# One stage of a decoder kernel: queries made in one go, two sequences mixed in turn, two scalings moved to ScalarE

## The chip, the cores and the metric

The kernel runs as one program on all 8 cores of one Trainium2 chip, with no communication between them. The metric is the device time of the slowest core in microseconds (us); lower is better. Engines: TensorE (PE, with its weight loads shown as PEld), VectorE (DVE), ScalarE (ACT), GpSimd (POOL), and SyncE (SP), which here issues DMAs only.

## The reference

A four-layer decoder for 32 sequences of 56 tokens of width 128, each with a context of 1500 tokens of width 96. The change touches one sublayer, the cross attention of layer 0:

```python
x1 = layernorm(modality1, ln1_g, ln1_b)      # modality1: normalized x, [32, 56, 128]
x2 = layernorm(modality2, ln2_g, ln2_b)      # modality2: context, [32, 1500, 96]
q = x1 @ Wq + bq
k = x2 @ Wk + bk
v = x2 @ Wv + bv
scores = jnp.einsum('bqe,bke->bqk', q, k) * scaling
attn = jax.nn.softmax(scores, axis=-1)
ctx = jnp.einsum('bqk,bke->bqe', attn, v)
return ctx @ Wo + bo                          # added to x
```

## The kernel before

Every core computes this sublayer for all 32 sequences. The weights are folded first (stage x0_weights): `wqk` [128, 96] holds Wq Wk^T with gains, `q_row` [1, 96] the queries' bias, `wvo` [97, 128] holds Wv Wo. So a query has 96 elements and is scored against the raw context, and the mix is taken over normalized context tokens. All is fp32; a matmul of fp32 shows as two load and two matmul records.

The stage itself (`normed_attend`, traced lines 2210 to 2471) works on one sequence m at a time. Its 1500 context tokens lie as LC = 12 chunks of LP = 125. For each m:

- SyncE loads `raw` (tokens, ring of 4) and `kT` (tokens transposed, ring of 4), 0.57 MB each.
- VectorE: `mean` sums each token (L2435) and scales the sum by -1/96 (L2438); `deviation` sums the squares (L2457) and scales them (L2460); `scale_scores` evicts the scores from PSUM times 1/std (L2419, two halves); `take_max` (L2428), `query_max` (L2445), `shift` (L2451); `normalize_mix` divides by the sum of the exponentials (L2408, L2410); `add` adds the projected output of two sequences to x (L2467).
- GpSimd: `centre` (L2342), `factors` (power -1/2, L2356), `normal` (L2361), `diagonal` (L2349).
- ScalarE: `take_squares` (L2376), `exponentials` (L2397), `keep_queries` (L2392), `keep_mix` (L2385, L2386).
- TensorE: `queries` (L2276 and a bias matmul L2277), `scores` (L2288: 12 matmuls, stationary 96x125 keys, moving 96x56 queries, in two halves over a PSUM ring of 3 banks), `turn_top` (L2296), `minus_max` (L2300), `mix` (L2311: 12 matmuls, stationary 125x56 exponentials, moving 125x97 tokens), `turn_mix` (L2318) and `project` (L2328, L2329), the last two once for every pair.

The order on each engine is written out by hand: `over_steps((ahead, work), ...)` runs over steps n and does for each work its sequence n + ahead, in the order listed. TensorE's order is turn_top(n), minus_max(n-1), turn_mix(n-4), scores(n+2), queries(n+3), mix(n-2), project(n-5). All engines issue in that order and wait on semaphores. The even sequence of a pair is mixed into PSUM partitions 0-55, the odd one into 64-119 (`rows_of`), in two banks. Rings that matter: scores buffer `sc` SCORES = 4 deep, tokens `tok` TOK = 8 deep.

## Time and profile before

| | us |
|---|---|
| median of 3 runs | 2664.69 |
| lowest, highest | 2657.65, 2671.33 |
| span of the profiled execution, slowest core (core 6) | 2642.5 |
| span of its fastest core (core 3) | 2598.5 |
| TensorE busy in core 6's span | 2087.8 (79%) |
| VectorE / ScalarE / GpSimd busy | 1704.3 / 994.6 / 821.5 |
| the changed stage on core 6, first score to last add | 397.8 to 718.1 |

The profile gives the profiled execution's span from its first to its last instruction and no separate time for it; the median of the timed runs is 22.2 us above the span of core 6. Busy time is summed over records; TensorE's matmuls are pipelined, so start-to-start distances are the better measure of what a matmul costs. The granted clock stands as a share of 2.4 GHz: 1.00 is 2.4 and 0.50 is 1.2 GHz.

### The profile page before, as it was taken

What the parts mean: (1) busy time and instruction counts of PE and PEld (TensorE: products, weight loads), DVE (VectorE), ACT (ScalarE), POOL (GpSimd) and SP (SyncE); (2) the same over time, 40 slices, a digit from 0 to 9 for tenths busy, and PEclk for the clock granted to TensorE, in tenths of its full rate; (3) what the DMA queues carried; (4) which work ended last, traced back from release to release, by engine and by line L of the source; (5) the groups of instructions that cost most, each with busy time, mean ns of one, the idle gap of its engine ahead of it and who ended that gap; (6) DMA issues with size and microseconds to landing.
All of it is one profiled execution on the core that took longest, in us unless ns stands there. A gap on an engine that the chain in (4) does not pass through costs nothing. (4 is left out here: it accounts for less than half of the span.)

```text
span 2642.5 us, 29826 instructions; the slowest of 8 cores (2598.5 to 2642.5 us)
## 1 busy us (share of the span) xinstructions
PE 2087.8 (79%) x10586; PEld 1573.5 (60%) x10586; DVE 1704.3 (64%) x2289; ACT 994.6 (38%) x1756; POOL 821.5 (31%) x734
## 2 busy tenths in 40 slices
PE   5999919999889997768889889889857645425777
PEld 4888819898777776755555555555525624415534
DVE  3555538877536665658988989989851359643661
ACT  2333312222167762335545545545512213112431
POOL 2370037766377763212222222222210103101210
PEclk9999955656689998869999999999976866566786
DMA  1000025433010000011111111111110020001200
GB/s 48 1 1 1 1 69 161 122 112 106 9 41 25 9 5 1 15 53 53 47 42 53 47 41 53 48 41 53 36 49 20 7 70 18 0 10 20 69 2 11
DMA packets 51285, 103.86 MB, mean 39 GB/s; under 512 B 13426, under 2 KB 32142, under 8 KB 51136
## 3 DMA queue, kind: packets, MB, share of 16 engines
q1 hardware_dynamic: 39482, 95.57, 12.2%
q10 hardware_dynamic: 11658, 6.39, 1.0%
q8 instruction: 86, 1.41, 0.2%
q14 instruction: 59, 0.48, 0.1%
HBM read 101.81 MB, written 0.14 MB: 39 GB/s over the span
## 5 line engine op out<-in xcount | busy, mean ns | idle before, releaser
L1862 PE MATMUL ps<-x_sc,x_tok 125*97 125x448 f32 x864 | 398.8, 595 | 0.0
L2029 DVE TENSOR_REDUCE x_top<-x_sc 125x448 f32<-125x1792 f32 x108 | 353.7, 3300 | 18.6 <-ACT x_sc L1977 18.0
L1982 ACT ACTIVATE x_sc<-x_sc 125x896 f32<-125x896 f32 x216 | 205.6, 952 | 357.6 <-DVE x_sc L2049 353.9
L2049 DVE TENSOR_TENSOR x_sc<-x_sc,ps 125x896 f32<-125x896 f32 x216 | 218.7, 1081 | 85.3 <-PE ps L1849 85.3
L1862 PEld LDWEIGHTS ps<-x_sc,x_tok 125*97 125x97 f32 x864 | 150.3, 183 | 150.0 <-issue 144.7
L1977 ACT COPY x_sc<-ps 125x448 f32<-125x448 f32 x432 | 212.3, 535 | 61.7 <-PE ps L1836 51.1
L1834 PE MATMUL ps<-x_q_high,x_k_high 96*125 96x448 f32 x432 | 182.0, 421 | 8.6 <-DVE x_q_low L2024 2.5
L1359 POOL TENSOR_TENSOR f_h_low<-f_h,f_h_high 128x448 fp32r<-128x448 f32 x128 | 155.2, 1225 | 60.0 <-ACT f_h_high L1391 58.0
L1932 POOL TENSOR_TENSOR x_diag<-ident,x_negmax 112x448 fp32r<-112x448 f32 x36 | 33.6, 932 | 425.6 <-DVE x_negmax L2041 425.6
L209 POOL TENSOR_SCALAR stat<-stat 112x4 f32<-112x4 f32 (+1 forms) x42 | 8.0, 191 | 500.4 <-DVE stat L194 415.1
L1836 PE MATMUL ps<-x_q_high,x_k_low 96*125 96x448 f32 x432 | 163.3, 378 | 0.0
L1835 PE MATMUL ps<-x_q_low,x_k_high 96*125 96x448 f32 x432 | 163.2, 378 | 0.0
L372 ACT ACTIVATE a_expo<-a_expo 112x448 f32<-112x448 f32 x112 | 64.6, 577 | 255.5 <-DVE a_expo L394 255.5
L2288 PE MATMUL ps<-x_qT,x_kT 96*125 96x56 f32 x768 | 131.1, 349 | 27.6 <-DMA x_kT<-in_ctxT 27.2
L250 PE MATMUL ps<-ident,xn 112*128 112x112 f32 x108 | 27.8, 407 | 153.8 <-DVE xn L197 153.8
L2288 PEld LDWEIGHTS ps<-x_qT,x_kT 96*125 96x125 f32 x768 | 128.1, 265 | 29.3 <-issue 27.4
L1923 POOL TENSOR_TENSOR x_k_low<-x_kT,x_k_high 96x1500 fp32r<-96x1500 f32 x36 | 121.2, 3368 | 16.1 <-ACT x_k_high L1973 16.1
L1842 PE MATMUL ps<-ident,x_top 125*112 125x125 f32 x144 | 31.1, 356 | 119.9 <-DVE x_top L2037 119.9
L1455 DVE TENSOR_TENSOR f_h<-f_h,ps 128x448 f32<-128x448 f32 x128 | 78.9, 617 | 70.8 <-ACT f_h L1382 70.8
L389 DVE TENSOR_REDUCE a_negmax<-ps 112x4 f32<-112x448 f32 x112 | 69.8, 623 | 83.4 <-PE ps L336 83.2
L2057 DVE RECIPROCAL x_inverse<-ps 1x448 f32<-1x448 f32 x36 | 106.7, 2964 | 18.9 <-PE ps L1862 17.8
L2311 PE MATMUL ps<-x_tok,x_sc 125*56 125x97 f32 x768 | 117.5, 341 | 1.0 <-ACT x_oT L2386 1.0
(499 smaller groups left out, 4757.1 us busy)
## 6 DMA issues: line engine op xcount, KB each, us to landing
x_kT<-in_ctxT SPq DMA_DIRECT2D x68, 562.5 KB, 8.7
x_tok<-in_ctx SPq DMA_DIRECT2D x36, 568.4 KB
x_raw<-in_ctx SPq DMA_DIRECT2D x32, 568.4 KB
f_w<-in_L_ffn_ew SPq DMA_DIRECT2D x12, 256.0 KB
f_raw<-in_L_ffn_WfcT SPq DMA_DIRECT2D x10, 256.0 KB
f_raw<-in_L_ffn_WprojT SPq DMA_DIRECT2D x10, 256.0 KB
x_top_tok<-in_ctx SPq DMA_DIRECT2D x4, 568.4 KB
x_top_kT<-in_ctxT SPq DMA_DIRECT2D x4, 562.5 KB
```

The lines of the kernel that those rows point to most:

```text
L1359: nc.gpsimd.tensor_tensor(h_low[:, u % RING, :], h[:, u % RING, :], h_high[:, u % RING, :], ALU.subtract).then_inc(s["low_pool"], 1)
L1834: nc.tensor.matmul(out, k_high[:, n % 2, c, :], queries_of(q_high, n), start=True, stop=False)
L1835: nc.tensor.matmul(out, k_high[:, n % 2, c, :], queries_of(q_low, n), start=False, stop=False)
L1836: nc.tensor.matmul(out, k_low[:, n % 2, c, :], queries_of(q_high, n), start=False, stop=True)\
L1862: last = nc.tensor.matmul(g.ps[0:DC + 1, 3 + 2 * (n % 2), 0:R], tok[:, n % CONTEXTS, c, :], sc[:, n % 2, c, :], start=(c == 0), stop=(c == ...
L1923: nc.gpsimd.tensor_tensor(k_low[:, n % 2, :, :], kT[:, n % 2, :, :], k_high[:, n % 2, :, :], ALU.subtract).then_inc(s["k_low"], 1)
L1977: nc.scalar.copy(sc[:, n % 2, c, :], g.ps[0:LP, c % RING, 0:R]).then_inc(s["copied"], 1)
L1982: nc.scalar.activation(part, part, ACT.Exp).then_inc(s["probs"], 1)
L2029: nc.vector.tensor_reduce(top[:, j, :], sc[:, n % 2, j * CP:(j + 1) * CP, :].rearrange("p c r -> p r c"), AX_X, ALU.max).then_inc(s["part_ ...
L2049: nc.vector.tensor_tensor(part, part, under(g.ps[0:LP, 4, 0:R], CE), ALU.add).then_inc(s["shifted"], 1)
L2288: last = nc.tensor.matmul(raw_scores(2 * m + h)[:, c * R:(c + 1) * R], kT[:, m % KEYS, h * HALF + c, :], qT[:, m % 2, :], start=True, stop ...
L2311: last = nc.tensor.matmul(mix_of(m), sc[:, m % SCORES, c, :], tok[:, m % TOK, c, :], start=(c == 0), stop=(c == LC - 1))
```

## The change

1. *Queries.* `queries` and `keep_queries` leave the loop. Ahead of it TensorE makes the queries of all 32 sequences in four matmuls (stationary `wqk`, moving a block of 448 columns of `xnT`), and VectorE and ScalarE evict two blocks each, adding the bias as a column (`q_col` instead of `q_row`). `qT` is now the whole-kernel tile `workT`.
2. *Mix.* `mix` does nothing for the even sequence of a pair and both for the odd one, chunk by chunk in turn: even into partitions 0-55, odd into 64-119. `SCORES` goes from 4 to 6 and `TOK` from 8 to 10; `normalize_mix`, `turn_mix`, `project` and `add` move one step back, and the turned mix shares a bank with the projection, with a wait on `added`.
3. *Scalings.* The scaling of the sum by -1/96 and of the squares by 1/96 (with epsilon) move from VectorE to ScalarE (`mean`, `spread`), each behind a semaphore. VectorE's order changes: `add` and `mean` now come first in a step.

```diff
         (bo[:], row(w["L0_xattn_bo"]))], twice=True)
-    wqk, wvo, q_row = sb("x0_wqk", [D, DC]), sb("x0_wvo", [DC + 1, D]), sb("x0_q_row", [1, DC])
+    wqk, wvo, q_col = sb("x0_wqk", [D, DC]), sb("x0_wvo", [DC + 1, D]), sb("x0_q_col", [DC, 1])
     key_mean = sb("x0_key_mean", [D, 1])
...
             pe.wait_ge(s["mixed_kept"], 1)
-            nc.tensor.matmul(g.ps[0:1, 3, 0:DC], bq[:], wkT[:], start=True, stop=False)
-            nc.tensor.matmul(g.ps[0:1, 3, 0:DC], b1[:], wqk[:], start=False, stop=True).then_inc(s["mixed"], 1)
+            nc.tensor.matmul(g.ps[0:DC, 3, 0:1], wkT[:], bq[:], start=True, stop=False)
+            nc.tensor.matmul(g.ps[0:DC, 3, 0:1], wqk[:], b1[:], start=False, stop=True).then_inc(s["mixed"], 1)
...
             dve.wait_ge(s["mixed"], 3)
-            link(nc.vector.tensor_copy(q_row[:], g.ps[0:1, 3, 0:DC]))
+            link(nc.vector.tensor_copy(q_col[:], g.ps[0:DC, 3, 0:1]))
             link(nc.vector.tensor_scalar(wqk[:], wqk[:], g1[:, 0:1], None, ALU.mult))
             link(nc.vector.tensor_copy(wvo[:], g.ps[0:DC + 1, 2, 0:D]))
-    normed_attend(nc, g, sb, wqk, q_row, wvo, bo)
-RAW, TOK, KEYS, SCORES, RING = 4, 8, 4, 4, 3
+    normed_attend(nc, g, sb, wqk, q_col, wvo, bo)
+RAW, TOK, KEYS, SCORES, RING = 4, 10, 4, 6, 3
 SECOND = 64
...
-def normed_attend(nc, g, sb, wqk, q_row, wvo, bo):
+def normed_attend(nc, g, sb, wqk, q_col, wvo, bo):
...
     raw, tok = sb("x0_raw", [LP, RAW, LC, DC + 1]), sb("x0_tok", [LP, TOK, LC, DC + 1])
-    kT, qT = sb("x0_kT", [DC, KEYS, LC, LP]), sb("x0_qT", [DC, 2, R])
+    kT, qT = sb("x0_kT", [DC, KEYS, LC, LP]), g.workT
     sc = sb("x0_sc", [LP, SCORES, LC, R])
...
     variance, rstd = sb("x0_variance", [LP, 2, LC]), sb("x0_rstd", [LP, 4, LC])
-    half = sb("x0_half", [LP, LC])
+    half, eps = sb("x0_half", [LP, LC]), sb("x0_eps", [LP, 1])
     top, negmax, diag = sb("x0_top", [LP, 2, R]), sb("x0_negmax", [R, 2, 1]), sb("x0_diag", [R, 2, 1, R])
...
     mix_of = lambda m: g.ps[rows_of(m), RING + m % 2, 0:DC + 1]
-    turned_mix = g.ps[0:DC + 1, RING + 1, 128:128 + TURN]
+    turned_mix = g.ps[0:DC + 1, RING + 4, 128:128 + TURN]
     turned_top = lambda m: g.ps[0:R, RING + 2 + m % 2, 0:LP]
     shifts = lambda m: g.ps[0:LP, RING + 2 + m % 2, LP:LP + R]
-    queries_of = lambda m: g.ps[0:DC, RING + 4, 0:R]
-    projection = g.ps[0:P, RING + 4, R:R + D]
+    made_queries = lambda b: g.ps[0:DC, b, 0:g.W]
+    projection = g.ps[0:P, RING + 4, 0:D]
...
-        for n in range(-6, g.B + 7):
+        for n in range(-6, g.B + 8):
             for ahead, work in works:
...
         def _(pe):
-            def queries(m):
-                if m:
-                    pe.wait_ge(s["q_kept"], m)
-                if m >= 8 + TB:
-                    pe.wait_ge(s["added"], (m - 8) // TB)
-                nc.tensor.matmul(queries_of(m), wqk[:], g.sequence_of(g.xnT, m), start=True, stop=False)
-                nc.tensor.matmul(queries_of(m), q_row[:], g.ones[0:1, 0:R], start=False, stop=True)\
-                    .then_inc(s["q"], 1)
             def scores(m):
-                pe.wait_ge(s["q_kept"], m + 1)
+                pe.wait_ge(s["q_kept"], g.NB)
                 pe.wait_ge(s[f"keys_{m % KEYS}"], 16 * (m // KEYS) + 16)
...
                         last = nc.tensor.matmul(raw_scores(2 * m + h)[:, c * R:(c + 1) * R], kT[:, m % KEYS, h * HALF + c, :],
-                                                qT[:, m % 2, :], start=True, stop=True)
+                                                g.sequence_of(qT, m)[0:DC, :], start=True, stop=True)
                     last.then_inc(s["scores"], 1)
...
             def mix(m):
+                if m % TB != TB - 1:
+                    return
                 pe.wait_ge(s["normal"], m + 1)
                 pe.wait_ge(s["probs"], m + 1)
-                if m >= 2:
+                if m >= TB + 1:
                     pe.wait_ge(s["normal_o"], m - 1)
-                if m >= TB + 1 and m % TB == TB - 1:
-                    pe.wait_ge(s["o_kept"], m // TB)
                 for c in range(LC):
-                    last = nc.tensor.matmul(mix_of(m), sc[:, m % SCORES, c, :], tok[:, m % TOK, c, :],
-                                            start=(c == 0), stop=(c == LC - 1))
-                last.then_inc(s["mixed"], 1)
+                    for n in (m - 1, m):
+                        last = nc.tensor.matmul(mix_of(n), sc[:, n % SCORES, c, :], tok[:, n % TOK, c, :],
+                                                start=(c == 0), stop=(c == LC - 1))
+                        if c == LC - 1:
+                            last.then_inc(s["mixed"], 1)
...
                     pe.wait_ge(s["normal_o"], m + 1)
+                    if m >= TB:
+                        pe.wait_ge(s["added"], m // TB)
                     nc.tensor.transpose(turned_mix, on[:, m // TB % 2, :], g.ident[0:TURN, 0:TURN])\
...
                     pe.wait_ge(s["o_kept"], t + 1)
-                    pe.wait_ge(s["q_kept"], min(m + 9, g.B))
                     if t:
...
-            pe.wait_ge(s["set"], 3)
-            over_steps((0, turn_top), (-1, minus_max), (-4, turn_mix), (2, scores), (3, queries), (-2, mix),
-                       (-5, project))
+            for b in range(g.NB):
+                nc.tensor.matmul(made_queries(b), wqk[:], g.block_of(g.xnT, b), start=True, stop=True)\
+                    .then_inc(s["q"], 1)
+            pe.wait_ge(s["set"], 4)
+            over_steps((0, turn_top), (-1, minus_max), (-5, turn_mix), (2, scores), (-2, mix), (-6, project))
...
             link(nc.gpsimd.memset(half[:], -0.5))
+            link(nc.gpsimd.memset(eps[:], EPS))
             over_steps((2, factors), (5, centre), (0, diagonal), (1, normal))
...
-            def keep_queries(m):
-                act.wait_ge(s["q"], m + 1)
+            def mean(m):
+                act.wait_ge(s["total"], m + 1)
                 if m >= 2:
-                    act.wait_ge(s["scores"], 2 * (m - 1))
-                nc.scalar.copy(qT[:, m % 2, :], queries_of(m)).then_inc(s["q_kept"], 1)
+                    act.wait_ge(s["centred"], m - 1)
+                nc.scalar.mul(minus_mean[:, m % 2, :], total[:, m % 2, :], -1.0 / DC).then_inc(s["mean"], 1)
+            def spread(m):
+                act.wait_ge(s["square_sum"], m + 1)
+                if m >= 2:
+                    act.wait_ge(s["rstd"], m - 1)
+                nc.scalar.activation(variance[:, m % 2, :], squares[:, m % 2, :], ACT.Identity, bias=eps[:, 0:1],
+                                     scale=1.0 / DC).then_inc(s["variance"], 1)
...
-            over_steps((-4, keep_mix), (4, take_squares), (-1, exponentials), (3, keep_queries))
+            act.wait_ge(s["set"], 4)
+            for b in range(0, g.NB, 2):
+                act.wait_ge(s["q"], b + 1)
+                nc.scalar.activation(g.block_of(qT, b)[0:DC, :], made_queries(b), ACT.Identity, bias=q_col[:, 0:1])\
+                    .then_inc(s["q_kept"], 1)
+            over_steps((6, mean), (-5, keep_mix), (4, take_squares), (3, spread), (-1, exponentials))
...
                 if m >= 2:
-                    dve.wait_ge(s["centred"], m - 1)
+                    dve.wait_ge(s["mean"], m - 1)
                 nc.vector.tensor_reduce(total[:, m % 2, :], raw[:, m % RAW, :, 0:DC], AX_X, ALU.add)\
                     .then_inc(s["total"], 1)
-                dve.wait_ge(s["total"], m + 1)
-                nc.vector.tensor_scalar(minus_mean[:, m % 2, :], total[:, m % 2, :], -1.0 / DC, None, ALU.mult)\
-                    .then_inc(s["mean"], 1)
...
                 if m >= 2:
-                    dve.wait_ge(s["rstd"], m - 1)
+                    dve.wait_ge(s["variance"], m - 1)
                 nc.vector.tensor_reduce(squares[:, m % 2, :], square[:, m % 2, :, :], AX_X, ALU.add)\
                     .then_inc(s["square_sum"], 1)
-                dve.wait_ge(s["square_sum"], m + 1)
-                nc.vector.tensor_scalar(variance[:, m % 2, :], squares[:, m % 2, :], 1.0 / DC, EPS, ALU.mult, ALU.add)\
-                    .then_inc(s["variance"], 1)
...
-            over_steps((1, scale_scores), (1, take_max), (-3, normalize_mix), (-1, shift), (0, query_max), (-6, add),
-                       (6, mean), (3, deviation))
+            for b in range(1, g.NB, 2):
+                dve.wait_ge(s["q"], b + 1)
+                nc.vector.tensor_scalar(g.block_of(qT, b)[0:DC, :], made_queries(b), q_col[:, 0:1], None, ALU.add)\
+                    .then_inc(s["q_kept"], 1)
+            over_steps((-7, add), (6, mean), (1, scale_scores), (1, take_max), (-4, normalize_mix), (-1, shift),
+                       (0, query_max), (3, deviation))
...
```

## Rows read from the trace of the kernel before

**Rows 1.** The list of cores (span, mean granted clock)

```profile
core 3: 2598.5 us, clock 0.831
core 6: 2642.5 us, clock 0.816
```

**Rows 2.** VectorE's add to x (L2467), core 6, then core 3

```profile
L2467 DVE TENSOR_TENSOR x<-x,ps x16: 266/268/289, 474.0 to 718.1; 112x128 f32<-112x128 f32 x16
...
L2467 DVE TENSOR_TENSOR x<-x,ps x16: 266/270/290, 468.8 to 674.1; 112x128 f32<-112x128 f32 x16
```

**Rows 3.** Waits of core 6, 390 to 725 us (total, times, longest)

```profile
DVE x_sc L2419 <- PE ps L2311: 64.6, 26, 7.7
...
PE ps L2288 <- DMA x_kT<-in_ctxT: 27.2, 1, 27.2
```

**Rows 4.** Windows: busy by engine, PEclk, DMA, GB/s; one pair core 6, three core 3

```profile
541.00:561.50 20.50, 20.50 (x117) 18.80 (x117) 15.26 (x24) 4.14 (x8) 13.36 (x9) 0.58 0.37 114
...
541.60:592.90 51.30, 48.93 (x348) 44.65 (x347) 47.80 (x70) 13.25 (x25) 40.13 (x25) 0.77 0.45 137
```

**Rows 5.** Windows of core 6 by clock

```profile
539.90:543.20 3.30, 3.30 (x30) 3.00 (x28) 2.78 (x5) 0.00 (x0) 2.11 (x1) 1.00 0.03 12
543.20:560.20 17.00, 17.00 (x88) 15.61 (x88) 12.51 (x19) 4.14 (x8) 11.28 (x7) 0.50 0.43 133
```

**Rows 6.** Timeline of TensorE, core 6, 1.2 GHz (start, us)

```profile
544.50 4.13 PE L2311 MATMUL ps<-x_tok,x_sc 125*56 125x97 f32 x24
548.55 0.77 PE L2328 MATMUL ps<-x_bo,ones 1*112 1x128 f32 x2
...
549.81 0.41 PE L2296 MATMUL ps<-ident,x_top 125*56 125x125 f32 x1
550.15 0.67 PE L2300 MATMUL ps<-x_diag,ones 56*125 56x56 f32 x2
550.75 0.52 PE L2318 MATMUL ps<-ident,x_on 120*97 120x120 f32 x1
551.06 5.14 PE L2288 MATMUL ps<-x_qT,x_kT 96*125 96x56 f32 x24
556.00 0.53 PE L2276 MATMUL ps<-xnT,x_wqk 128*96 128x56 f32 x2
...
556.95 3.81 PE L2311 MATMUL ps<-x_tok,x_sc 125*56 125x97 f32 x24
```

**Rows 7.** Timeline of TensorE at 2.4 GHz, core 3, then core 6

```profile
576.06 0.29 PE L2296 MATMUL ps<-ident,x_top 125*56 125x125 f32 x1
576.28 0.42 PE L2300 MATMUL ps<-x_diag,ones 56*125 56x56 f32 x2
576.63 2.83 PE L2288 MATMUL ps<-x_qT,x_kT 96*125 96x56 f32 x24
579.29 0.39 PE L2276 MATMUL ps<-xnT,x_wqk 128*96 128x56 f32 x2
...
700.85 2.23 PE L2311 MATMUL ps<-x_tok,x_sc 125*56 125x97 f32 x24
```

**Rows 8.** Timeline of core 6: the first raw tokens are summed

```profile
375.89 1.35 DVE L2435 TENSOR_REDUCE x_total<-x_raw 125x12 f32<-125x1152 f32 x1 [8.16 <-DMA x_raw<-in_ctx]
```

**Rows 9.** VectorE's two scalings, core 6 (ns min/median/max)

```profile
L2438 DVE TENSOR_SCALAR x_minus_mean<-x_total x32: 172/1158/2287, 377.3 to 652.8; 125x12 f32<-125x12 f32 x32
...
L2460 DVE TENSOR_SCALAR x_variance<-x_squares x32: 172/173/1161, 393.8 to 685.6; 125x12 f32<-125x12 f32 x32
```

**Rows 10.** Timeline of TensorE, core 6, two other stages at 2.4 GHz

```profile
201.30 1.03 PE L336 MATMUL ps<-a_kT,a_qT 64*112 64x112 f32 x8
...
2369.58 0.70 PE L1651 MATMUL ps<-f_w,f_hT 64*112 64x128 f32 x8
```

**Rows 11.** Weight loads of scores and mix, core 6 (ns min/median/max)

```profile
L2288 PEld LDWEIGHTS ps<-x_qT,x_kT x768: 183/330/337, 397.8 to 695.8; 96*125 96x125 f32 x192
...
L2311 PEld LDWEIGHTS ps<-x_tok,x_sc x768: 126/216/218, 430.6 to 715.5; 125*56 125x56 f32 x192
```

## The prediction

> **What bounds the kernel now.** I read the list of cores first [rows 1]: core 6 is the slowest, 2642.5 us, and core 3 the fastest, 2598.5 us. The profile has no time of its own beyond the span; the median of the runs is 2664.7 us, 22.2 us above the span of core 6, and I carry these 22.2 us over unchanged. The only stage that the change touches is the second half of x0. On core 6 scoring starts when the first keys land, after 27.2 us of idle TensorE [rows 3], at 397.8 us, and the last add to x is at 718.1 us; on core 3 the last add is at 674.1 us [rows 2]. So the 44 us between these two cores are all made here, and the slowest core is the one to be costed.
>
> The windows of one pair of sequences show the bound [rows 4]; their busy times stand in the order TensorE, its loads, VectorE, ScalarE, GpSimd. On core 6 a pair takes 20.5 us and TensorE is busy for 20.50 of them, VectorE for 15.3, GpSimd for 13.4, ScalarE for 4.1. The 64.6 us in which VectorE waits for the mix [rows 3] are TensorE's lateness seen from the other side. The mean clock is 0.58: 1.2 GHz for 17 us and 2.4 GHz for about F = 2 x (0.58 - 0.50) x 20.5 = 3.3 us; the two levels stand next to each other in [rows 5]. Core 3 runs the same program at 17.1 us a pair (51.3 us for three) at a mean clock of 0.77, which makes F = 2 x 0.27 x 17.1 = 9.2 us. There TensorE is 95% and VectorE 93% busy.
>
> The order of TensorE on core 6 [rows 6] gives the cost of each piece at 1.2 GHz, start to start: mix 4.05 us (544.50 to 548.55), projection 1.26, transposed maxima 0.34, spread of the maxima 0.60, turn of the output 0.31, scores 4.94 (551.06 to 556.00), queries 0.95. A pair has two of each but one projection and one turn: 2 x (4.05 + 0.34 + 0.60 + 4.94 + 0.95) + 1.57 = 23.3 us. At 2.4 GHz [rows 7]: maxima 0.22, spread 0.35, scores 2.66, mix 2.2; for queries, projection and turn I take half of the slow value. That is 2 x (2.2 + 0.22 + 0.35 + 2.66 + 0.48) + 0.79 = 12.6 us. A pair with F us at full clock then takes F + (1 - F/12.6) x 23.3. With F = 3.3 that is 20.5 us, as measured; with 9.2 it is 15.5, and core 3, partly held by VectorE, takes 17.1. So the formula holds where TensorE is the bound.
>
> **The change part by part.** *Queries.* Two matmuls per sequence go from the loop: 2 x 0.95 = 1.9 us a pair at 1.2 GHz. In their place stand four wide ones ahead of the loop. A mix record of 97 columns takes 4.05/24 = 169 ns, 1.74 ns a column, so 448 columns in two records take 1.6 us and four such matmuls 6.2 us. They start with the stage, in place of the first small ones, and lie inside the 27.2 us in which TensorE waits for keys; the four evictions (two on VectorE, two on ScalarE, each about 0.6 us) come out about when the first raw tokens do, at 375.9 [rows 8]. Cost nothing; without that cover it would be 7 us. No DMA is moved ahead of another. The loop also loses the waits between queries, their copy and the scores.
>
> *Mean and variance scaled on ScalarE.* VectorE loses two tiny instructions per sequence, but the first takes 1.16 us in the median and 0.17 at least [rows 9]: it stands still while GpSimd works. VectorE gets back about 1.3 us per sequence. On the slowest core VectorE is not the bound, so this earns nothing there directly; it lowers the floor. After it, VectorE has 15.3 - 2 x 1.3 = 12.7 us of work a pair and GpSimd still 13.4 [rows 4]. With handovers I take 14 us a pair as the floor. ScalarE takes two instructions of about 0.2 us per sequence onto its 4.1 of 20.5 us. Behind ScalarE's new wait for the sum of squares stands the exponential; it comes out within a VectorE step of 6.5 us while the mix that wants it is a whole step later, so I cost it at nothing. If it were late, it would cost up to the 1.3 us of one reduction per pair.
>
> *Deeper rings, and the mix once per pair.* The scores buffer goes from 4 to 6 and tokens from 8 to 10, since the mix of the even sequence now waits for the odd one. VectorE's scaling then waits for a mix at least a step older than now, so its 64.6 us of waiting go; TensorE is always full, so this by itself moves nothing. The last pair is mixed one step later: 1 or 2 us at the end.
>
> *The mix itself* is the large term. The trace has no two matmuls in different column halves in turn, so I bound it. From above: no overlap, 2 x 4.05 = 8.1 us a pair, as now. From below: full overlap of the streams, 4.05 us. The nearest row is another stage where two matmuls in rows 0-63 are followed by two in rows 64-127: eight records of 128 columns in 0.70 us, against 1.03 us for eight of 112 columns that stay in one half [rows 10]. Halves of the array do work at once there. What remains serial is loading: a load of 125 columns takes 330 ns and one of 56 takes 216 at 1.2 GHz [rows 11], so 1.65 ns a column, 92 ns for 56 and 48 x 92 = 4.4 us a pair. The same 1.65 x 125 = 206 ns is just the pace of the scores (4.94/24), which supports it. I take 4.4 us at 1.2 GHz and 2.2 at 2.4.
>
> The Trainium skill, TensorEngine Tiling (Array Packing), Key Properties, says that tiles run loads and matmuls in parallel; the row above agrees for row halves, and no row here shows column halves. By TensorE: Matmul & The Clock Gate, Measured speedup vs the span model, three column tiles gave 2.38x; by that the pair's mix would be about 8.1/2 = 4.1 us rather than 4.4.
>
> **The sum.** After the change a pair has at 1.2 GHz 2 x (4.94 + 0.34 + 0.60) + 1.57 + 4.4 = 17.7 us of TensorE work, and at 2.4 GHz 2 x (2.66 + 0.22 + 0.35) + 0.79 + 2.2 = 9.5 us. What F will be is the real choice. Now the clock rises near the end of a mix burst and falls during scores: of the two bursts of a pair, one is followed by 2.4 GHz on core 6, and more than one on core 3 (F 3.3 and 9.2). After the change there is one burst of 4.4 us, about as long as one now. I take half of 3.3, 1.7 us a pair: 1.7 + (1 - 1.7/9.5) x 17.7 = 16.2 us. The gain is 4.3 us a pair. Over 15 pairs (320 us of stage are 15.6 pairs; the first is set by the ramp of the loads) that is 64 us, less 2 for the tail: 62. Predicted: 2664.7 - 62 = 2603 us.
>
> Without any full clock (F = 0) a pair takes 17.7 and the gain is 42 us, 2625. With F = 3.3 it is 14.9 and the gain 84, 2583. At the floor of 14 it is 2572 with the ramp and tail. The likeliest case's own range is 2583 to 2625.
>
> **Rivals.** *A, clock wins big:* the denser mix keeps the clock up on all cores and VectorE and GpSimd become the bound: 14 to 14.9 us a pair, 2568 to 2583. For it: core 3 keeps 0.77 with the same instructions. Against: core 6 does not, and the time is the slowest core's. Chance 0.2.
>
> *B, no overlap:* the halves don't run together. TensorE has 17.7 + 3.7 = 21.4 us slow and 11.6 fast. The burst is then 8.1 us long, so a stretch of full clock is near certain: F = 3.3 gives 18.6 us, a gain of 27, 2638; F = 6.6 gives 15.8, 2596. For it: no row of column halves. Chance 0.17, mostly at 2638.
>
> *C, slower:* in turn, each load must wait for the stream ahead of it. Then a record costs 92 + 169 = 261 ns slow, 12.5 us a pair. The slow pair is 17.7 - 4.4 + 12.5 = 25.8, the fast one 13.6; with F = 3.3, 22.8 us, 35 us slower, 2700. It decides against the change as long as F stays under 6 us a pair. Against it: loads overlap streams in the same rows now (a load of 216 ns and a stream fit in 169 ns start to start). The Trainium skill speaks for it: TensorE: Matmul & The Clock Gate, Part 3, The mechanism, says that loads overlap matmuls in flight only when the row group differs, and both halves use all rows; the trace of before does not agree, with its 169 ns. Chance 0.05.
>
> *D, nothing:* a wait that I miss (raw loads behind VectorE's new first wait, the exponential) eats the gain: 2664. Chance 0.05.
>
> **How the numbers follow.** Mine 0.53, A 0.20, B 0.17, C 0.05, D 0.05. The range 2568 to 2642 holds mine, A and B. 0.5% is 13 us, about what a measurement of this kernel can tell. Faster: mine, A and B, less a little for B's end, 0.88. Same 0.06, slower 0.06.
>
> **What would show it.** The window of a pair at 16 to 17 us with TensorE still full on the slowest core; mix records starting in pairs, 24 for a sequence in about 2.2 us slow; scores unchanged at 4.94 slow; query records 8 in all, before 376 us; VectorE's wait for the mix gone; the last add of core 6 near 656 us. A mix burst of 8 us shows B, of 12 us C. The prediction is wrong above all if the clock does something else than one rise for every other burst.

## The result, and the profile after

The changed kernel takes 2618.61 us in the median (2613.95 to 2638.39, 4 runs), the kernel before, on the same chip, 2661.17 us (2647.99 to 2671.33). The ratio is 0.9852, 95% interval 0.9815 to 0.989: faster, by 1.5%. In some executions of either kernel the cores of one die have a lower granted clock and the time is some per cent longer; one of the four of the changed kernel (2638.39 us) is such a one, and the ratios leave them out. On another chip it was 2605.75 us beside 2649.07, ratio 0.9848 (0.9826 to 0.9869). The forecast was 2603 us and a gain of 62 us; the medians differ by 42.6 us.

The list of cores after, its slowest and its fastest:

```profile
core 3: 2612.2 us, clock 0.800
...
core 6: 2596.0 us, clock 0.812
```

Before, the spans of the slowest and the fastest core lay 44 us apart [rows 1]. Now they lie within 16 us. The last add shows why:

| last add to x, us | core 0 | 1 | 2 | 3 | 4 | 5 | 6 | 7 |
|---|---|---|---|---|---|---|---|---|
| before | 711.8 | 714.1 | 676.4 | 674.1 | 711.4 | 679.1 | 718.1 | 712.1 |
| after | 672.9 | 671.6 | 674.8 | 674.4 | 672.7 | 673.0 | 671.9 | 675.6 |

Five cores gained 36 to 46 us, and the three that had been early gained 6 us at most. The time is the slowest core's, so what the five gained counts.

Slowest core against slowest core (core 6 before, core 3 after), by the starts of the sixteen adds: the first moved from 474.0 to 466.7 us (7.3 us gained in the ramp), the twelfth from 692.4 to 652.7, the last from 718.1 to 674.4. The eleven pairs between the first and the twelfth took 19.86 us each before and 16.91 after: 32.4 us. The tail from the twelfth gave 4.1 us. In sum 43.7.

The timeline of TensorE after, core 3 (start, duration, engine and line, tiles, shapes, count; in brackets the idle time before and its releaser), answers to [rows 6]:

```profile
547.18 4.13 PE L2296 MATMUL ps<-x_tok,x_sc 125*56 125x97 f32 x48
551.24 0.77 PE L2315 MATMUL ps<-x_bo,ones 1*112 1x128 f32 x2
...
552.50 0.41 PE L2280 MATMUL ps<-ident,x_top 125*56 125x125 f32 x1
...
553.75 5.14 PE L2272 MATMUL ps<-workT,x_kT 96*125 96x56 f32 x24
558.68 0.41 PE L2280 MATMUL ps<-ident,x_top 125*56 125x125 f32 x1
...
559.62 5.29 PE L2272 MATMUL ps<-workT,x_kT 96*125 96x56 f32 x24
564.84 4.13 PE L2296 MATMUL ps<-x_tok,x_sc 125*56 125x97 f32 x48
568.90 0.60 PE L2315 MATMUL ps<-x_bo,ones 1*112 1x128 f32 x2
569.43 0.47 PE L2316 MATMUL ps<-x_wvo,x_oT 97*112 97x128 f32 x2
569.74 0.27 PE L2280 MATMUL ps<-ident,x_top 125*56 125x125 f32 x1
...
570.53 3.62 PE L2272 MATMUL ps<-workT,x_kT 96*125 96x56 f32 x24
575.06 0.38 PE L2280 MATMUL ps<-ident,x_top 125*56 125x125 f32 x1 [0.92 <-DVE x_sc L2450]
```

Both sequences of a pair are mixed in 4.06 us (547.18 to 551.24), as long as one took before. From burst to burst at 1.2 GHz are 17.66 us (547.18 to 564.84). After the next burst the matmuls run at twice the speed for a while (0.27 instead of 0.41 us at 569.74), and what they win is partly lost at once: at 575.06 TensorE has stood idle for 0.92 us. VectorE over the same stretch shows why:

```profile
547.28 1.33 DVE L2456 TENSOR_REDUCE x_squares<-x_square 125x12 f32<-125x1152 f32 x1
552.74 0.29 DVE L2463 TENSOR_TENSOR x<-x,ps 112x128 f32<-112x128 f32 x1 [4.13 <-PE ps L2316]
552.95 1.34 DVE L2437 TENSOR_REDUCE x_total<-x_raw 125x12 f32<-125x1152 f32 x1
...
569.94 0.29 DVE L2463 TENSOR_TENSOR x<-x,ps 112x128 f32<-112x128 f32 x1 [4.36 <-PE ps L2316]
570.15 1.34 DVE L2437 TENSOR_REDUCE x_total<-x_raw 125x12 f32<-125x1152 f32 x1
571.41 0.91 DVE L2421 TENSOR_TENSOR x_sc<-ps,x_rstd 125x336 f32<-125x336 f32 x2
572.35 1.39 DVE L2430 TENSOR_REDUCE x_top<-x_sc 125x56 f32<-125x672 f32 x1
...
574.08 0.83 DVE L2450 TENSOR_TENSOR x_sc<-x_sc,ps 125x672 f32<-125x672 f32 x1
```

The add stands first in VectorE's step and needs the projection, which TensorE makes after the mix. VectorE waits for it 4.1 to 4.4 us in each of these pairs, and only then does the add, the sum, scaling, maxima and the shift, 569.94 to 574.91. TensorE's next step, at 575.06, is released by that shift. The waits of core 3 from 390 to 725 us (total, times, longest) answer to [rows 3]:

```profile
DVE x L2463 <- PE ps L2316: 65.9, 16, 6.2
...
PE ps L2272 <- DMA x_kT<-in_ctxT: 24.9, 2, 23.6
```

The 64.6 us of VectorE's waiting for the mix are gone, and 65.9 us of waiting for the projection stand in their place. The windows (busy TensorE, loads, VectorE, ScalarE, GpSimd; clock, DMA share, GB/s), two pairs of core 3:

```profile
530.00:565.00 35.00, 33.97 (x220) 31.02 (x221) 26.08 (x40) 9.31 (x20) 27.39 (x19) 0.55 0.42 133
565.00:600.00 35.00, 34.00 (x226) 31.14 (x228) 25.85 (x39) 9.55 (x22) 27.42 (x17) 0.55 0.51 150
```

TensorE, 20.50 of 20.50 us busy in [rows 4], now idles 1.0 us in 35, and its clock is lower, 0.55 against 0.58.

The rest of the kernel, which the change leaves alone, took 1924.4 us behind the last add on both cores of [rows 1] (span less last add). After, it took from 1924.1 to 1937.8 us. The windows from 1140 to 1340 us, core 3 after, then core 6 after, show where the largest part of the odd 14 us of the slowest core is lost: by the starts of the same VectorE instructions, core 3 is 3 us behind core 6 at 1100 us and 12 us behind at 1340.

```profile
1140.00:1340.00 200.00, 187.88 (x648) 117.38 (x647) 170.05 (x119) 106.06 (x168) 47.50 (x32) 0.81 0.16 47
...
1140.00:1340.00 200.00, 172.85 (x660) 106.63 (x659) 175.95 (x124) 106.16 (x168) 48.68 (x33) 0.94 0.16 47
```

Same program, clock 0.81 instead of 0.94. Core 3 loses another 8 us on core 6 around 1900 us and gets some of it back. Why one core and not another isn't settled; it took a part of the gain in this execution.

### The profile page after: what moved, and what is told of

Read it like the earlier page. It is cut to its first block and busy times, and to the rows that moved or that the text cites. A ratio compares the mean times of both kernels' runs of the same rounds, so it can differ in the third digit from the quotient of the medians.

```text
span 2612.2 us, 29549 instructions; the slowest of 8 cores (2596.0 to 2612.2 us)
## 1 busy us (share of the span) xinstructions
PE 2062.2 (79%) x10466; PEld 1538.9 (59%) x10466; DVE 1662.8 (64%) x2227; ACT 1004.1 (38%) x1790; POOL 819.1 (31%) x735
## 5 line engine op out<-in xcount | busy, mean ns | idle before, releaser
L1862 PE MATMUL ps<-x_sc,x_tok 125*97 125x448 f32 x864 | 409.9, 609 | 0.0
L2272 PE MATMUL ps<-workT,x_kT 96*125 96x56 f32 x768 | 154.8, 390 | 27.9 <-DMA x_kT<-in_ctxT 24.9
L2272 PEld LDWEIGHTS ps<-workT,x_kT 96*125 96x125 f32 x768 | 150.7, 305 | 31.3 <-issue 29.5
L372 ACT ACTIVATE a_expo<-a_expo 112x448 f32<-112x448 f32 x112 | 64.6, 577 | 255.4 <-DVE a_expo L394 255.4
L1923 POOL TENSOR_TENSOR x_k_low<-x_kT,x_k_high 96x1500 fp32r<-96x1500 f32 x36 | 121.2, 3367 | 16.3 <-ACT x_k_high L1973 16.3
L1943 POOL CAST x_inverse_high<-x_inverse 1x448 fp32r<-1x448 f32 x36 | 20.0, 554 | 303.7 <-issue 261.5
```

The costliest lines, as they stand in the source:

```text
L1862: last = nc.tensor.matmul(g.ps[0:DC + 1, 3 + 2 * (n % 2), 0:R], tok[:, n % CONTEXTS, c, :], sc[:, n % 2, c, :], start=(c == 0), stop=(c == ...
L1923: nc.gpsimd.tensor_tensor(k_low[:, n % 2, :, :], kT[:, n % 2, :, :], k_high[:, n % 2, :, :], ALU.subtract).then_inc(s["k_low"], 1)
L2272: last = nc.tensor.matmul(raw_scores(2 * m + h)[:, c * R:(c + 1) * R], kT[:, m % KEYS, h * HALF + c, :], g.sequence_of(qT, m)[0:DC, :], st ...
```

## The experiments

The theory after the first result: *the new wait for the projection holds TensorE (theory 1)*, and beside it: the scalings moved to ScalarE keep VectorE from being the bound (theory 2), the halves in turn give the gain (theory 3). A recorded expectation counts its theories anew; which one is meant stands in it. All numbers below are of the changed stage: "pair" is the mean over eleven pairs, from the first to the twelfth add.

| kernel | pair, mean of cores | pair, slowest core | last adds | time, us | ratio (interval) |
|---|---|---|---|---|---|
| before | 18.61 | 19.86 | 674 to 718 | 2661.17 | 1 |
| changed | 16.74 | 16.91 | 672 to 676 | 2618.61 | 0.9852 (0.9815 to 0.989) |
| 1 add later | 15.92 | 16.40 | 659 to 665 | 2596.24 | 0.981 (0.9793 to 0.9827) |
| 2 mix one after other | 17.77 | 17.89 | 686 to 690 | 2627.55 | 0.9922 (0.9903 to 0.9942) |
| 3 before + scalings | 16.21 | 17.53 | 658 to 690 | 2608, 2616 | none |
| 4 before + queries | 17.17 | 17.85 | 671 to 690 | 2616.94 | 0.9891 (0.9862 to 0.9919) |
| 5 same half | 18.11 | 18.24 | 690 to 698 | 2631.23 | none |
| 6 before + scalings + queries | 14.78 | 16.31 | 631 to 686 | 2592 to 2619 | 0.9827 (0.9705 to 0.9949) |
| 7 changed, scalings back | 17.77 | 18.01 | 684 to 691 | 2657.23 | none |
| 8 as 6, deep rings | 14.67 | 15.62 | 631 to 670 | 2590 to 2620 | 0.9823 (0.9632 to 1.0013) |
| 9 changed again | 16.62 | 16.92 | 670 to 675 | 2605.75 | 0.9848 (0.9826 to 0.9869) |
| 10 add later again | 15.58 | 16.05 | 653 to 664 | 2596, 2600 | none |
| 11 add later, mix one after other | 15.26 | 15.40 | 654 to 666 | 2594, 2598 | 0.9815 (0.9786 to 0.9844) |
| 12 add last | 19.93 | 20.04 | 709 to 711 | 2647.14 | 0.9998 (0.9981 to 1.0015) |

Two times, or a range, are those of two or three executions; "none" means that there were too few for an interval, and experiments 5 and 7 are one execution each. Times are to be compared by their ratios, as the chips differ: "before" and "changed" are of one chip, 1 to 4 of a second, where the kernel before took 2647.03 us, and 5 to 12 of a third, where it took 2649.07. In the profiles of experiments 7 and 12 the cores 4 and 5 began to score 40 us late, at 435 to 442 us, and are left out of the stage's columns; the time of 7 is theirs and says nothing on the edit.

**1. The add behind the maxima.**

```diff
-            over_steps((-7, add), (6, mean), (1, scale_scores), (1, take_max), (-4, normalize_mix), (-1, shift),
+            over_steps((6, mean), (1, scale_scores), (1, take_max), (-7, add), (-4, normalize_mix), (-1, shift),
```

> The changed kernel with one work moved in VectorE's order: the add to x stands behind take_max instead of at the head of the step, so that VectorE sums, scales and takes the maximum during the mix burst and does not stand still for the projection. Nothing else differs. Theory 1 (the wait for the projection at the head of VectorE's step is what makes a stretch of 2.4 GHz worth 0.3 us instead of 2.8 per two pairs, since the scores are done and TensorE waits): VectorE's wait for the projection falls from 66 us to under 15, two pairs take 32 to 33 us instead of 35.0, the last add comes at 645 to 660 us instead of 672 to 676, the kernel gains 15 to 30 us on the changed one. Rival (TensorE at 1.2 GHz is the bound whatever VectorE does, 17.7 us a pair): two pairs stay at 34 to 35 us, last add at 670 or later.

The waits (390 to 725 us) and a window of core 0:

```profile
DVE x L2463 <- PE ps L2316: 42.6, 16, 4.9
540.00:577.00 37.00, 36.98 (x267) 34.66 (x269) 32.17 (x48) 10.71 (x23) 32.14 (x20) 0.59 0.49 145
```

The last adds come 11 us earlier in the mean of the cores, 8 to 13 us core by core. The wait for the projection falls from 65.9 us to 39 to 43 on the eight cores, where under 15 was expected, and the last adds, expected at 645 to 660 us, come at 659 to 665. TensorE is full again, at a clock of 0.56 to 0.59 (450 to 640 us): in the eleven pairs its idle time is 0.1 to 2.2 us a core, against 4.2 to 7.3 in the changed kernel. So theory 1 holds in its direction, by one name moved in a list, and at the lower end of its size.

**2. The mix of a pair one sequence after the other.**

```diff
-                for c in range(LC):
-                    for n in (m - 1, m):
+                for n in (m - 1, m):
+                    for c in range(LC):
```

> The changed kernel, but the 12 chunks of the even sequence are mixed first and the 12 of the odd one after them, each still in its own column half. Theory 1 (taking turns between the halves is what overlaps them): the burst takes 8.1 us at 1.2 GHz instead of 4.1, a pair has 21.7 us of slow TensorE work; with the longer burst the clock rises more often, F 3.4 us a pair or more, so a pair takes 17 to 19 us and the last add comes at 680 to 700 us. Rival (the load of the next half overlaps anyway, or turns don't matter): burst 4 to 5 us and no change in the total.

TensorE, core 3:

```profile
546.44 0.38 PE L2280 MATMUL ps<-ident,x_top 125*56 125x125 f32 x1 [1.59 <-DVE x_sc L2450]
...
552.71 5.36 PE L2296 MATMUL ps<-x_tok,x_sc 125*56 125x97 f32 x48
558.00 0.47 PE L2315 MATMUL ps<-x_bo,ones 1*112 1x128 f32 x2
```

The mix takes 5.29 us (552.71 to 558.00) and not the 8.1 us expected for 1.2 GHz, since the clock rises within it. So the halves in turn are worth 1.2 us of burst here, and 1.0 us a pair, 15 us of stage. TensorE idles 1.59 us a pair behind VectorE's late shift, more than with the halves in turn.

**5. In turn, but both in the same column half.**

```diff
-    mix_of = lambda m: g.ps[rows_of(m), RING + m % 2, 0:DC + 1]
+    mix_of = lambda m: g.ps[0:R, RING + m % 2, 0:DC + 1]
```

> The changed kernel, the two sequences still chunk by chunk in turn, but both in the same column half (PSUM partitions 0 to 55 of two banks). Theory 1 (it is the column halves that run together): 48 mix records take 8.1 us at 1.2 GHz again, as before the change, and the last add comes near the 687 us of the run with one sequence after the other. Rival (taking turns between two banks is enough): 4.1 us and 672 to 676 us as the changed kernel.

TensorE, core 0:

```profile
554.15 5.84 PE L2296 MATMUL ps<-x_tok,x_sc 125*56 125x97 f32 x48
559.92 0.47 PE L2315 MATMUL ps<-x_bo,ones 1*112 1x128 f32 x2
```

5.77 us, a rise of the clock included, and 18.11 us a pair. Two microseconds of mix records alone, all at 1.2 GHz, leave the clock out of it: core 3 of the changed kernel, then core 0 here (busy TensorE, loads; clock, DMA share, GB/s):

```profile
548.00:550.00 2.00, 2.00 (x30) 2.00 (x28) 0.50 0.51 131
...
555.00:557.00 2.00, 2.00 (x15) 2.00 (x14) 0.50 0.51 103
```

Half as many records run. In the changed kernel they start in twos, 6 to 7 ns apart, every 161 ns; here singly, every 161 ns. The order alone gives nothing; the overlap comes from the two column halves.

**3. Before, with only the two scalings on ScalarE.** The first of the two:

```diff
                 nc.vector.tensor_reduce(total[:, m % 2, :], raw[:, m % RAW, :, 0:DC], AX_X, ALU.add)\
                     .then_inc(s["total"], 1)
-                dve.wait_ge(s["total"], m + 1)
-                nc.vector.tensor_scalar(minus_mean[:, m % 2, :], total[:, m % 2, :], -1.0 / DC, None, ALU.mult)\
-                    .then_inc(s["mean"], 1)
...
+            def mean(m):
+                act.wait_ge(s["total"], m + 1)
...
+                nc.scalar.mul(minus_mean[:, m % 2, :], total[:, m % 2, :], -1.0 / DC).then_inc(s["mean"], 1)
...
-            over_steps((-4, keep_mix), (4, take_squares), (-1, exponentials), (3, keep_queries))
+            over_steps((-4, keep_mix), (4, take_squares), (-1, exponentials), (3, keep_queries), (6, mean), (3, spread))
```

> The kernel before with one part of the change: the two scalings on ScalarE (placed last in its step). Queries, mix and rings as before. Theory 1 (TensorE sets the pace at 20.5 us a pair on the slow cores): no gain there, last add at 711 to 718 us on cores in the slow rhythm; on cores in the fast rhythm, where VectorE was 93% busy, up to 1 us a pair. Rival (VectorE's lateness feeds back on TensorE): all cores at 680 us or earlier.

That no slow core would gain fell. Windows of core 3:

```profile
470.00:620.00 150.00, 149.37 (x1079) 136.94 (x1078) 117.89 (x178) 48.15 (x111) 124.58 (x75) 0.78 0.46 135
```

Five of eight cores run a pair in 15.8 us, the slowest in 17.53. TensorE is busy for 149.4 of 150 us at a clock of 0.78, where core 6 before had 148.3 at 0.60 and core 3 142.8 at 0.77. With VectorE's two small instructions away, no core stays in the slow rhythm of [rows 4]. Mean over the cores, this edit alone ends the stage at 671 us, where the whole change ends it at 673. The rival's 680 us or earlier on all cores was missed by core 7, at 689.5.

**4. Before, with only the queries made up front** (`queries` and `keep_queries` out of the loop, four matmuls of 448 columns ahead of it, `q_col`, as in the diff of the change).

> The kernel before with one part of the change: queries of all sequences in four matmuls ahead of the loop. Mix, rings and scalings as before. Theory 1: a pair loses 1.9 us of slow TensorE work, 21.4 us in place of 23.3; with the same 3.3 us of full clock 18.7 us a pair, last add near 690 us on the slow cores; on the fast ones VectorE holds them near 674. Rival (the clock settles to the same rhythm of 20.5 us a pair because less work in a pair only shifts where it rises): last add at 711 to 718 us on most cores.

A pair takes 17.17 us in the mean, 1.4 less than before, and the slowest core 17.85; 18.7 was expected, and the rival of an unchanged rhythm fell. VectorE, with both scalings still on it, is busy for 133.5 of 150 us on core 1, against 110.4 on core 3 of the changed kernel.

**6. Before, with scalings and queries, no change to the mix,** and **8. the same with tokens 10 and scores 6 deep.**

> The kernel before with two parts of the change, the scalings on ScalarE and the queries up front; the mix stays one sequence at a time with rings of 4 and 8. Theory 2, formed after the run with the scalings alone (freeing VectorE keeps TensorE fed, so that each rise of the clock is used, and two bursts of mix a pair give more rises than one): clock near 0.8 in the steady part, a pair takes about 14.5 to 15.5 us, last add 645 to 662 us, earlier than the changed kernel's 672 to 676. Rival (the paired mix is what carries the gain): last add 668 or later on most cores.

> As the run with scalings and queries, with the rings of the change too (scores 6, tokens 10), still one sequence mixed at a time. If the shallow rings hold VectorE or GpSimd back, the last add comes 3 us or more earlier than without; if not, within 3 us of it. Either way it has every part of the change but the paired mix, so the difference to the changed kernel is the paired mix with its order: theory 2 expects this one to be the earlier, the forecast's reason (the overlap of the halves is the main gain) the later.

Windows of experiment 6, core 6, then core 3:

```profile
470.00:620.00 150.00, 148.24 (x1170) 136.12 (x1170) 131.78 (x207) 50.99 (x103) 136.35 (x85) 0.86 0.44 135
...
470.00:620.00 150.00, 150.00 (x1009) 138.77 (x1008) 118.66 (x179) 45.92 (x93) 123.88 (x75) 0.71 0.47 144
```

The two parts add up: 18.61 less 2.40 and 1.44 is 14.77, measured 14.78. The third part, the mixing of pairs with VectorE's new order, then costs 2.0 us a pair in the mean (14.78 to 16.74). What it gives is evenness: in experiment 6 the last adds lie 55 us apart, some cores at a clock of 0.86 and some at 0.71 with TensorE full or nearly so on both, and the slowest core (686.4) sets the time. In time experiments 6 and 8 and the changed kernel beside them (2604 to 2606 us) can't be told apart. So theory 3 falls: the paired mix overlaps, but the gain is there without it. How much of the 2.0 us is the pairing stays open, since it was not run with the old order of VectorE; the place of the add accounts for 0.8 to 1.0. The deep rings change a pair by 0.1 us; the last adds come 8.5 us earlier in the mean with them, but lie 39 us apart in that run, so their part isn't settled.

**7. The changed kernel with the scalings back on VectorE.**

> The changed kernel with the two scalings back on VectorE, all else as changed. Theory 2 (VectorE's chain from the projection to the maximum decides what a rise is worth, and VectorE loses 1.3 us a sequence again): TensorE waits more, a pair takes 18 to 19 us instead of 17.5, last add 680 to 700 us. Rival of the prediction (TensorE at 1.2 GHz bounds, the scalings are hidden): last add within 3 us of the changed kernel, 670 to 679.

Waits of core 0, 450 to 640 us:

```profile
PE ps L2272 <- DVE x_sc L2421: 14.0, 16, 1.7
```

A pair takes 1 us more (17.77 against 16.74), a little less than expected, and TensorE now waits for the scaling of the scores. With experiment 3 it bears theory 2 out, in one execution.

**9 to 12.** The changed kernel and the later add once more on one chip; the later add with the mix of experiment 2; and the add at the very end of VectorE's step.

> The changed kernel once more, on the same chip as the three that follow. The stage ends at 671.6 to 675.6 us on all cores and a pair takes 17.5 us, as in its first profile; time 2610 to 2625 us.

> The add behind take_max once more. If its lead over the changed kernel is real and not the chip's, it comes out 15 to 25 us faster than the changed kernel beside it, with last adds near 662 us. If the lead was chance of two different jobs, both come out within 8 us of each other.

> The add behind take_max, and the two sequences of a pair mixed one after the other instead of in turn. Theory 1 (the stage is bound by TensorE's work, and the two edits are independent): the mix costs 4 us more a pair at 1.2 GHz, less what the second burst brings in 2.4 GHz, so the last adds come 13 to 16 us later than with the add behind take_max alone, near 676 us, about 2610 us in all. Rival (once VectorE does not hold TensorE, dense bursts of twice the length keep the clock up, and the overlap in the column halves is worth nothing): last adds at 655 to 665 us, TensorE's clock 0.70 or more, about 2595 us.

> The add as the very last work of VectorE's step, behind the sum of squares. If what costs is only that VectorE's chain up to the maxima starts behind the add, this is as good as the add behind take_max (last adds 658 to 666 us). If any wait for the projection delays VectorE, the later place wins some more: the 39 to 43 us of waiting for the projection go below 15, and the last adds come at 645 to 655 us.

Experiment 9 is 16.62 us a pair and 2604 to 2606 us, below the 17.5 and the 2610 to 2625 expected. In 10 the stage ends 7 to 18 us earlier than in 9, core by core; the times are 2596 and 2600 against 2604 to 2606, a lead of 4 to 10 us and less than the 15 to 25 expected. In the stage the lead shows on every core; in time it rests on two executions against three, and a part of it is lost in later stages (core 4: 1934.6 us behind the last add, against 1924.1 in 9).

Experiment 11 went the rival's way. TensorE of its core 6, then the windows of that core:

```profile
561.89 0.27 PE L2280 MATMUL ps<-ident,x_top 125*56 125x125 f32 x1
...
562.68 2.77 PE L2272 MATMUL ps<-workT,x_kT 96*125 96x56 f32 x24
...
565.84 4.58 PE L2272 MATMUL ps<-workT,x_kT 96*125 96x56 f32 x24
570.34 5.44 PE L2296 MATMUL ps<-x_tok,x_sc 125*56 125x97 f32 x48
```

```profile
470.00:620.00 150.00, 149.87 (x1047) 141.33 (x1046) 122.70 (x187) 47.17 (x97) 129.42 (x79) 0.72 0.46 137
```

Without the overlap the mix takes 5.4 us (570.34 to 575.71) or 6.1 (555.06 to 561.18), but each burst of this stretch is followed by scores at 2.4 GHz (2.77 us at 562.68; 5.14 at 1.2 GHz). The clock is 0.72, against 0.56 to 0.64 on the cores of experiment 10, and a pair takes 15.26 us against 15.58. The times, 2594 and 2598 us against 2596 and 2600, are the same. Against experiment 2 only the add has moved, and a pair is 2.5 us shorter: there TensorE, held by a VectorE that waits for the projection, was idle for 16.3 us in the eleven pairs, here for 0.1 or 0.2.

Experiment 12 brought a new wait. TensorE of core 2, then VectorE:

```profile
549.16 0.67 PE L2284 MATMUL ps<-x_diag,ones 56*125 56x56 f32 x2
552.51 0.49 PE L2306 MATMUL ps<-ident,x_on 120*97 120x120 f32 x1 [2.68 <-DVE x L2463]
```

```profile
549.87 0.85 DVE L2450 TENSOR_TENSOR x_sc<-x_sc,ps 125x672 f32<-125x672 f32 x1 [1.70 <-PE ps L2284]
...
552.10 0.27 DVE L2463 TENSOR_TENSOR x<-x,ps 112x128 f32<-112x128 f32 x1
```

VectorE's wait for the projection is down to 5.4 us, as expected, yet the stage ends at 710 us and not at 645 to 655. In the changed kernel the turned mix shares the projection's bank, so it waits for the add. The add now stands behind the shift and the sum of squares, and TensorE idles 2.68 us in a pair like this one, 33.1 us in 15 pairs, with its scores queued behind. The clock of 470 to 620 us is 0.50 to 0.52 on the cores counted. The turned mix in a bank of its own was not tried.

## Why the prediction was right, and what in it was wrong

*Direction, range and stage.* Faster, inside the range and inside the likeliest case's own range of 2583 to 2625; the gain is made in the stage named. That the total came out so near is in part luck: the term called the large one, the mix, isn't what carries the gain, and one that was to earn nothing directly, the scalings, is.

*Queries: right.* They start with the stage, before the keys, and take less than the 6.2 us of the forecast; the next row is the first scoring matmul:

```profile
366.91 5.36 PE L2320 MATMUL ps<-xnT,x_wqk 128*96 128x448 f32 x8 [1.84 <-PEq L96]
395.92 0.43 PE L2272 MATMUL ps<-workT,x_kT 96*125 96x56 f32 x1 [23.65 <-DMA x_kT<-in_ctxT]
```

*The mix: right as a duration, wrong as the large term.* Full overlap, a little better than taken: 4.06 us for 48 records, predicted 4.4. The 4.1 us that the prediction sets beside it does not follow from the 2.38x of the Trainium skill for three column tiles (TensorE: Matmul & The Clock Gate, Measured speedup vs the span model): shared out that would be 1.6x for two, an estimate, and measured is 2.0x (8.1 / 4.06). The loads set no bound at the 92 ns estimated for one, as a record starts every 84.6 ns (4.06 / 48). The Trainium skill, TensorEngine Tiling (Array Packing), Key Properties, has tiles run loads and matmuls in parallel; by that the trace agrees. The rule behind rival C (the Trainium skill, TensorE: Matmul & The Clock Gate, Part 3, The mechanism: loads overlap matmuls in flight only where the row group differs) it contradicts if the rule is taken alone, since both halves use the same rows; the paragraph above it there also lets a load for the background weight buffer run ahead, and no run here tells whether these do. Rivals B and C fell with the same row. But experiments 6 and 8, without the paired mix, take 14.78 and 14.67 us a pair, and the changed kernel 16.74; taking the overlap out of the changed kernel costs 1.0 us a pair (experiment 2), and once the add stands later it costs nothing (experiment 11 beside 10). What the shorter burst saved went back through the clock.

*TensorE's work of a pair: right.* 17.7 us at 1.2 GHz, measured 17.66.

*The clock: about right in amount.* 0.55 over the 34.15 us of two pairs (adds at 552.74 and 586.89) is F = 2 x 0.05 x 34.15 = 3.4, 1.7 us a pair as taken: one rise behind every other burst. Over the eleven pairs each core has six or seven rises for eleven bursts, 20.5 to 27.3 us of full clock, 2.1 a pair in the mean. On core 6 before it was 51.2 us, 4.7 a pair, and not the 3.3 of the one window that the forecast read.

*The step that failed* is "so this by itself moves nothing", said of VectorE's waiting, and with it the formula that lets TensorE be full at F = 1.7, which gave 16.2 us. The waiting was not removed but moved to the head of VectorE's step, in front of all that TensorE needs next. A steady pair takes 17.1 us (34.15 / 2), 0.9 more. The prediction puts no price on `add` standing first; its rival D names the raw loads behind that wait and not the projection. Experiment 1 gets 0.8 us of a pair back. With the full clock that both had over the eleven pairs (2.1 and 2.2 us a pair) the formula gives 15.9 and 15.8 us: experiment 1 took 15.92 and the changed kernel 16.74. So the formula holds once the add stands later; of the 0.8 us some 0.4 is TensorE's idle time, and the rest isn't separated. The floor of 14 us was no floor either: core 6 of experiment 6 took 13.59 us a pair. Rival A, with the clock up on all cores, did not come about: 0.55 to 0.57 on every core after (470 to 620 us).

*The count of pairs.* I multiplied by 15. The steady rhythm holds for eleven pairs, and core 6 before took 19.86 us in their mean, not 20.5, as some of its pairs took 17.4 (514.4 to 531.8). So the steady part gave 11 x 2.95 = 32.4 us in place of 15 x 4.3 = 64, and ramp and tail, costed at minus 2, gave 7.3 and 4.1. Of the 1.35 us a pair between 4.3 and 2.95, the base is 0.6 (20.5 for 19.86) and the pair after is 0.7 (16.2 for 16.91).

*The scalings: wrong in kind.* "This earns nothing there directly" was said of the slowest core. Experiment 3 brings the slowest pair from 19.86 to 17.53 us by this edit alone, and experiment 7 loses 1 us a pair by taking it back. Core 6's 100% busy TensorE did not mean that VectorE was without effect. The windows fit it that whether TensorE's work ran at 1.2 or 2.4 GHz hung on when that work came to it (clock 0.60 on core 6 before, 0.68 to 0.79 in experiment 3); no run shows by which wait.

*The 22.2 us carried over* were no fixed cost around the span: the profiled execution of the changed kernel took 2613.95 us, 1.75 above the span of its slowest core. They were a difference between executions: if the profiled one of the kernel before lay as little above its span, an estimate, it took 2644 us, less than any of the four timed. From the span alone the forecast would have been 2642.5 - 62 = 2580.5 us, 38 below the measured median, so what was carried over and the too large gain partly cancelled, which is luck too. The step on the gain is the one that missed: 62 us forecast, 43.7 measured in the stage, and the last add of core 6 at 671.9 us, not 656.

## What to carry to other kernels

When two engines hand work back and forth, an engine that is 100% busy at a varying clock need not be the only bound: ask what it would do in half the time, and who would then be late. When an order is rewritten, read what now stands first in each engine's step, what it waits for, and what is queued behind it: against its place in the middle, one add cost 11 us of stage at the head, and 48 us at the end, where a shared bank made TensorE wait for it. And price what a denser schedule does to the clock with it; here a mix in half the time and a mix in full came out alike once nothing else held them.

## What the runs showed of the hardware

- fp32 matmuls with 56 stationary columns, in turn between column halves: 84.6 ns from start to start in the mean of a burst (4.06 us / 48, changed kernel); 169 ns in one half (4.05 us / 24, before). The load records last 217 ns each, so they overlap one another too.
- TensorE's clock falls to 1.2 GHz in the scores (56 moving columns) without any idle time on the engine, and rises at the end of a mix: within or behind six or seven of eleven bursts of at most 4.1 us on each core of the changed kernel, and within each of the 88 bursts (eleven on eight cores), 5.0 to 6.9 us long, in each of experiments 2, 5 and 11.
- Two scalings of 125x12 elements: 1.16 us in the median for the first on VectorE [rows 9], 212 and 304 ns on ScalarE.
- The same program on eight cores settled near 19.8 or near 16.7 us a pair before, and of 13.6 to 16.3 us in experiment 6. Which core fell into which differed between executions.
